# Expert stage: weights' rests times rounded tokens only, in two halves of the array, with the loop body regrouped in pairs

### Which function is being tuned?

```python
def _moe(tokens, router_w, w1, b1, w2, b2):
    ...
    combine = jnp.zeros((N, E), tokens.dtype).at[jnp.arange(N)[:, None], re].set(rw)
    out = tokens
    for e in range(E):
        h = jax.nn.gelu(tokens @ w1[e] + b1[e], approximate=False)
        y = h @ w2[e] + b2[e]
        out = out + combine[:, e:e + 1] * y
    return out
...
h = h + _L0_ffn_ref(_layernorm(h, axis=-1), L0_ffn_router_w, L0_ffn_w1, L0_ffn_b1, L0_ffn_w2, L0_ffn_b2)
```

### What does the change do?

`up_low` is multiplied by the rounded tokens alone (64 rows). Two chunks are done together: chunk 2p uses rows 0 to 63 of the array with `xs[0:D]`, chunk 2p + 1 uses rows 64 to 127 with a copy of the rounded tokens that a new DMA brings there (`x_copy`). The bias product of the down side, in fp32 before, becomes fp32r with the bias split into a rounded part and a rest, and stands with the residual; the gates are loaded twice more for it. On TensorE a body is now: pair 0 of up, spreads 0 and 1, residual and bias, turn_back, down, pair 1 of up, spreads 2 and 3, turn. A pair of up waits until the Gelu of both chunks of the pair before has read `ps_up`. ScalarE copies `ps_down` ahead of chunks 2 and 3, and VectorE does gates 2 and 3 last.

```diff
@@ -235,8 +236,8 @@
...
                      A["L0_ffn_w2"].rearrange("(k two) f c -> (two f) k c", two=2)),
-                    (P["up_bias"][:, :], A["L0_ffn_b1"].rearrange("(k two) f -> (two f) k", two=2)),
-                    (P["down_bias"][0:NE, :], A["L0_ffn_b2"]), (P["down_bias"][NE:2 * NE, :], A["L0_ffn_b2"])]
+                    (P["up_bias"][:, :], A["L0_ffn_b1"].rearrange("(k two) f -> (two f) k", two=2))]
+        weights += [(P["bias_raw"][at + i * NE:at + (i + 1) * NE, D:2 * D], A["L0_ffn_b2"]) for at in (0, GATE_COPY) for i in range(2)]
         assert len(weights) == WEIGHT_LOADS
...
@@ -775,7 +777,18 @@
...
                         pool.wait_ge(sel_cleared, 1)
-                        nc.gpsimd.tensor_copy(P["sel"][0:2 * NE, :], P["sel_raw"][:, :])
+                        nc.gpsimd.tensor_copy(P["sel"][0:2 * NE, :], P["sel_raw"][:, :]).then_inc(sel_cleared, 1)
+                    if t == 6:
+                        pool.wait_ge(sel_cleared, 2)
+                        pool.wait_ge(rstd_ready, t + 1)
+                        nc.gpsimd.tensor_copy(P["down_bias"][:, :], P["bias_raw"][:, :]).then_inc(bias_rounded, 1)
+                    if t == 8:
+                        pool.wait_ge(bias_rounded, 1)
+                        pool.wait_ge(rstd_ready, t + 1)
+                        low = P["down_bias"][GATE_COPY:2 * GATE_COPY, :]
+                        nc.gpsimd.tensor_tensor(low, P["bias_raw"][GATE_COPY:2 * GATE_COPY, :], low.bitcast(F32),
+                                                ALU.subtract).then_inc(bias_rounded, 1)
+                        pool.wait_ge(bias_rounded, 2)
 
...
@@ -920,6 +933,7 @@
...
         gate = [scratch(f"gate_stage{i}", [128, GT], F32R) for i in range(RING)]
+        x_copy = [scratch(f"rounded_again{i}", [128, GT], F32R) for i in range(RING)]
         hidden = scratch("hidden", [128, CH * GT])
...
@@ -959,10 +973,13 @@
...
                         sp.wait_ge(downed, g - (RING - 1))
-                    for i in range(2):
-                        sp.dma_start(gate[r][i * NE:(i + 1) * NE, :].bitcast(F32),
-                                     P["gates"][i, bass.ds(g, 1)].rearrange("o e b t -> (o e) (b t)")
-                                     ).then_inc(gate_loaded[r], 16)
+                    sp.dma_start(x_copy[r][D:2 * D, :].bitcast(F32), P["xs"][0:D, bass.ds(g * GT, GT)].bitcast(F32)
+                                 ).then_inc(inputs_loaded[r], 16)
+                    for at in (0, GATE_COPY):
+                        for i in range(2):
+                            sp.dma_start(gate[r][at + i * NE:at + (i + 1) * NE, :].bitcast(F32),
+                                         P["gates"][i, bass.ds(g, 1)].rearrange("o e b t -> (o e) (b t)")
+                                         ).then_inc(inputs_loaded[r], 16)
 
...
@@ -998,37 +1015,40 @@
...
             def _(pe):
-                def up(g, c, edge):
-                    if at_least(edge, 0, 1) or c >= 2:
-                        pe.wait_ge(activated, g * CH + (c - 1))
+                def up(g, r, p, edge):
+                    if at_least(edge, 0, 1) or p:
+                        pe.wait_ge(activated, g * CH + 2 * p)
+                    if p == 0:
+                        pe.wait_ge(inputs_loaded[r], loads_of(g, r))
                     x = P["xs"][:, bass.ds(g * GT, GT)]
-                    nc.tensor.matmul(ps_up[c % 2][:, 0:GT], P["up_high"][:, c * 128:(c + 1) * 128], x,
-                                     start=True, stop=False)
-                    nc.tensor.matmul(ps_up[c % 2][:, 0:GT], P["up_low"][:, c * 128:(c + 1) * 128], x,
-                                     start=False, stop=True).then_inc(upped, 1)
+                    at = [slice((2 * p + s) * 128, (2 * p + s + 1) * 128) for s in range(2)]
+                    for s in range(2):
+                        nc.tensor.matmul(ps_up[s][:, 0:GT], P["up_high"][:, at[s]], x, start=True, stop=False)
+                    nc.tensor.matmul(ps_up[0][:, 0:GT], P["up_low"][0:D, at[0]], x[0:D, :], start=False,
+                                     stop=True).then_inc(upped, 1)
+                    nc.tensor.matmul(ps_up[1][:, 0:GT], P["up_low"][D:2 * D, at[1]], x_copy[r][D:2 * D, :], start=False,
+                                     stop=True).then_inc(upped, 1)
 
                 def spread(g, r, c, edge):
-                    if c == 0:
-                        pe.wait_ge(gate_loaded[r], loads_of(g, r))
                     if at_least(edge, 0, 1):
...
 
-                def residual(g, edge):
+                def residual(g, r, edge):
                     if at_least(edge, 1, 1):
...
                                      skip_group_check=True)
+                    nc.tensor.matmul(ps_down[:, 0:GH], P["down_bias"][:, :], of_half(gate[r][:, :], 1), start=False,
+                                     stop=False, skip_group_check=True)
                     nc.tensor.matmul(ps_down[0:D, 0:GH], P["stack_ident"][:, D:2 * D], of_half(x, 0), start=False,
                                      stop=False, skip_group_check=True)
+                    nc.tensor.matmul(ps_down[0:D, 0:GH], P["down_bias"][:, D:2 * D], of_half(gate[r][:, :], 0),
+                                     start=False, stop=False, skip_group_check=True)
 
                 def down(g, r, edge):
-                    for s in range(2):
-                        nc.tensor.matmul(ps_down[side(s), 0:GH], P["down_bias"][:, :],
-                                         of_half(gate[r][:, :].bitcast(F32), s), start=False, stop=False,
-                                         skip_group_check=True)
                     for c in range(CH):
...
@@ -1063,19 +1083,23 @@
...
                     q = r % 2
-                    for c in range(CH):
-                        if c == CH // 2 and edge == 3:
-                            pe.wait_ge(updated, 1)
-                            choice_turn(nc, pe, C, P, LAST, late_gates)
-                        if c == CH // 2 and within(edge, 1):
-                            residual(g - 1, edge)
-                        if within(edge, 0):
-                            up(g, c, edge)
-                            spread(g, r, c, edge)
+                    if within(edge, 0):
+                        up(g, r, 0, edge)
+                        spread(g, r, 0, edge)
+                        spread(g, r, 1, edge)
+                    if edge == 3:
+                        pe.wait_ge(updated, 1)
+                        choice_turn(nc, pe, C, P, LAST, late_gates)
+                    if within(edge, 1):
+                        residual(g - 1, (r - 1) % RING, edge)
                     if within(edge, 2):
...
                         down(g - 1, (r - 1) % RING, edge)
+                    if within(edge, 0):
+                        up(g, r, 1, edge)
+                        spread(g, r, 2, edge)
+                        spread(g, r, 3, edge)
                     if within(edge, 4):
...
@@ -1105,14 +1129,14 @@
...
                         norm_square(nc, act, L, g - 3, 1 - q)
-                    if within(edge, 0):
-                        hidden_chunk(g, 2, edge)
-                        hidden_chunk(g, 3, edge)
                     if within(edge, 1):
...
                         nc.scalar.activation(y[1 - q][:, :], ps_down[:, 0:GH], ACT.Copy).then_inc(copied, 1)
+                    if within(edge, 0):
+                        hidden_chunk(g, 2, edge)
+                        hidden_chunk(g, 3, edge)
                     if within(edge, 4):
...
@@ -1136,18 +1160,16 @@
...
                         norm_centre(nc, dve, L, h_at(g - 3), g - 3, 1 - q)
+                    if main:
+                        gate_chunk(g, q, 0, edge)
+                        gate_chunk(g, q, 1, edge)
+                    if edge == 3:
+                        choice_low(nc, dve, C, LAST, late_gates)
                     if scaled:
...
                         norm_scale(nc, dve, L, halves(xn[q][:, :], GB), g - 4, q)
-                    if main:
-                        gate_chunk(g, q, 0, edge)
-                        gate_chunk(g, q, 1, edge)
-                    if edge == 3:
-                        choice_low(nc, dve, C, LAST, late_gates)
-                    if main:
-                        gate_chunk(g, q, 2, edge)
                     if within(edge, 2):
...
@@ -1158,6 +1180,7 @@
...
                     if main:
+                        gate_chunk(g, q, 2, edge)
                         gate_chunk(g, q, 3, edge)
...
@@ -1819,7 +1842,7 @@
...
             router=sb("router", [128, 2 * NE]), stack_ident=sb("stack_ident", [128, 2 * D], F32R),
-            down=sb("down", [128, CH * D]), up_bias=sb("up_bias", [128, CH]), down_bias=sb("down_bias", [128, D]),
+            down=sb("down", [128, CH * D]), up_bias=sb("up_bias", [128, CH]), down_bias=sb("down_bias", [128, 2 * D], F32R),
             sel=sb("sel", [128, CH * 128], F32R),
...
```

More of the change, by code:

```diff
@@ L26 @@
 RING = 4
-WEIGHT_LOADS = 19
+WEIGHT_LOADS = 21
```

(10 more changed lines are left out.)

### Where does the old version spend its time?

How to read it: one execution, slowest core, us unless ns; L and a number is a source line. 1 busy time by engine, 2 the same in 40 slices (tenths; PEclk the granted TensorE clock), 3 DMA queues, 4 the chain that set the end, 5 groups by cost and what they waited for, 6 DMA issues and landing times. The chain is left out here.

```text
span 860.5 us, 19957 instructions
## 1 busy us (share of the span) xinstructions
PE 781.8 (91%) x5634; PEld 575.7 (67%) x5634; DVE 581.1 (68%) x1454; ACT 469.1 (55%) x1096; POOL 220.2 (26%) x342
## 2 busy tenths in 40 slices
PE   6989555899999993999999999999969999999996
PEld 3769555678888871444454444444439999999996
DVE  1886888288888881455555555555555888888886
ACT  4871544356666651555555555555545565555553
POOL 3451744012222234211111111111121232232322
PEclk9999655799999995999999999999998999999999
DMA  9920234212111114222222221222200111111111
GB/s 179 200 28 2 69 88 101 69 28 48 47 46 47 46 48 103 67 61 58 74 61 56 76 60 55 74 64 55 64 15 20 28 29 37 27 27 37 27 28 36
DMA packets 109183, 49.14 MB, mean 57 GB/s; under 512 B 92855, under 2 KB 108299, under 8 KB 109148
## 3 DMA queue, kind: packets, MB, share of 16 engines
q1 hardware_dynamic: 108548, 48.61, 24.4%
q10 hardware_dynamic: 312, 0.08, 0.1%
q0 software_dynamic: 288, 0.02, 0.0%
HBM read 29.01 MB, written 13.37 MB: 49 GB/s over the span
## 5 line engine op out<-in xcount | busy, mean ns | idle before, releaser
L1372 ACT ACTIVATE attn<-at_scores 96x768 f32<-96x768 f32 x128 | 96.3, 802 | 37.9 <-PE at_scores L1296 37.9
L104 POOL TENSOR_TENSOR ln_variance<-ln_power,norm_consts 96x4 f32<-96x4 f32 x64 | 16.1, 252 | 370.6 <-DVE ln_power L98 370.6
L1410 DVE COPY xm<-at_xm 128x384 f32<-128x384 f32 x64 | 35.7, 558 | 105.7 <-PE at_xm L1282 105.7
L1296 PE MATMUL at_scores<-xm,x_scored 64*96 64x384 f32 x512 | 99.4, 507 | 3.4 <-issue 2.7
L1303 PE MATMUL at_ax<-attn,x_tokens 96*64 96x384 f32 x512 | 95.3, 493 | 0.0
L1414 DVE COPY attn_x<-at_ax 128x384 f32<-128x384 f32 x128 | 70.8, 555 | 34.6 <-PE at_ax L1303 31.2
L1130 DVE TENSOR_TENSOR gated<-hidden,ex_gate 128x384 f32<-128x384 f32 x128 | 68.8, 550 | 27.0 <-ACT hidden L1093 15.1
L1611 PE MATMUL la_y<-down_low,hidden_high 128*128 128x256 f32 (+1 forms) x384 | 83.1, 298 | 0.0
L1611 PE MATMUL la_y<-down_high,hidden_high 128*128 128x256 f32 (+1 forms) x384 | 78.3, 286 | 0.4 <-DVE chosen_output L1752 0.4
L1611 PE MATMUL la_y<-down_high,hidden_low 128*128 128x256 f32 (+1 forms) x384 | 78.0, 285 | 0.0
L1093 ACT ACTIVATE hidden<-ex_up,up_bias 128x384 f32<-128x384 f32 x128 | 69.1, 578 | 6.2 <-PE ex_up L1007 4.3
(11 more groups left out here) (187 smaller groups left out, 1729.9 us busy)
## 6 DMA issues: line engine op xcount, KB each, us to landing
x_projected<-xt_dram SPq DMA_DIRECT2D x64, 96.0 KB, 2.4
x_scored<-xt_dram SPq DMA_DIRECT2D x64, 96.0 KB, 2.4
image<-in_x SPq DMA_DIRECT2D x8, 441.0 KB
xs<-ln_high SPq DMA_DIRECT2D x32, 96.0 KB, 2.3
xs<-ln_low SPq DMA_DIRECT2D x32, 96.0 KB, 2.3
xn_dram<-ln_out SPq DMA_DIRECT2D x32, 96.0 KB, 1.7
xt_dram<-ln_turned SPq DMA_DIRECT2D x64, 48.0 KB, 2.0
x_tokens<-xn_dram SPq DMA_DIRECT2D x32, 96.0 KB, 2.0
```

The costliest lines, as they stand in the source:

```text
L1296: last = nc.tensor.matmul(ps_s[b % 2][0:T, bank(s)], x[q][side(s), b * T:(b + 1) * T], mv, start=True, stop=True)
L1372: nc.scalar.activation(attn[b][:, :].rearrange("p (s n) -> p s n", s=2), ps_s[b % 2][0:T, :].rearrange("p (s n) -> p s n", s=2)[:, :, 0:CH ...
L1410: nc.vector.tensor_copy(m[q][:, k * GT:(k + 1) * GT], ps_m[:, bank(0)]).then_inc(even_copied, 1)
```

### How fast was the old version?

| | us |
|---|---|
| time, median of 3 runs (lowest to highest) | 864.51 (864.3 to 864.61) |
| the profiled execution, its own time | 862.32 |
| its span | 860.5 |
| PE busy in the span | 781.8 (91%) |
| DVE busy | 581.1 (68%) |
| ACT busy | 469.1 (55%) |
| first and last `ex_up` matmul of the experts stage start at | 164.4 and 314.3 |
| PE, DVE, ACT busy in the 20 us from 240 to 260, in that stage | 20.00, 16.56, 12.64 |

### What was predicted before the run?

TensorE was taken to bound the stage; its work falls some 0.6 us a group, but a ring through the Gelus makes 5.09 us against 4.82, 0.27 x 31 = 8.4 us slower: 873 us, between 864 and 881.

### Did it help?

The kernel now needs 5.0% more time.

The changed kernel takes 906.05 us (median of 4 runs, 904.18 to 912.13) against 864.4 us for the kernel before on the same chip (863.85 to 864.61): a ratio of 1.0495, 95% interval 1.0446 to 1.0544. It is slower by 41.65 us.

What follows compares the result with a forecast made beforehand.

Steps and rivals of the forecast that it cites:

- the new wait: Experts stage, TensorE: up pair 0 of the next group waits until both Gelus have emptied the two banks, 1.66 us.
- The ring: Experts stage, one group: chain of up pairs, spreads, residual and bias, turn_back, down and Gelu wait sets the period, 5.09 us.
- The halves save two of twelve product slots, 0.39 us a group: Up products on TensorE: two of twelve matmuls, 0.19 us each, vanish if the halves of the array run together.
- Pair 0 of the next group waits for both Gelus of pair 1: Between groups on TensorE: low product to Gelu 0.51, two Gelus 1.05, TensorE on about 0.1 later, 1.66 us.
- The period is 5.09 us: One group after the change: 5.09 us against 4.82 before, 0.27 x 31 = 8.4 us slower.
- The period before was 4.82 us: One group of the kernel before: 254.74 - 249.92 = 4.82 us, with about 31 such periods.
- The extra DMAs add little: Added loads of the stage: together with GpSimd's bias copies they add little to the kernel time; no separate size given.
- VectorE and ScalarE fit in the period: Experts stage: both engines do the same work as before and fit in the 5.09 us of a group.
- The bias in fp32r: Down side on TensorE: the bias falls from 0.37 us to two short fp32r products, 0.18 us.

### Why was the prediction wrong?

The direction and the mechanism of the new wait were right: slower, and by a ring through the Gelus. The ring is the closed chain that sets the period of a group: pair 0 of the up products, the spreads, residual and bias, turn_back and down, pair 1, then the wait until ScalarE has taken the Gelu of both its chunks. The size was not right: 873 us with a range up to 881 was forecast, 906.05 us was measured, against 864.4 us before.

- **The halves save two of twelve product slots, 0.39 us a group: wrong, and this is the step that failed.** The two low products of a pair do start together, but the switches between products over 128 rows and over 64 rows were put at nothing, and they cost more than the two slots. (The 0.19 us a slot is a mean of six, the first of which stood behind a break and took 0.28; the slots without a break take 0.17 to 0.18.) A pair of chunks with its spreads takes 1.37 us with halves and 1.16 us with the low products over all 128 rows, one after the other. With the full rows put back alone the kernel took 890.9 us and a group 5.435 us, against 906.05 and 5.835. With the half rows alone in the kernel before, 64 rows chunk by chunk and nothing else changed, it took 907.1 us (one run) and a group 6.203 us in place of 4.773: 0.18 us for each of eight switches. Where products over 64 rows follow each other, in the attention stage, they show no such cost. This fits what the Trainium skill states in "TensorEngine Tiling (Array Packing)", Key Properties, that "Changing tiling mode (not just tile) drains the TensorE". Of the switch of rows the traces agree, with 0.18 us. The Trainium skill, in "TensorEngine Tiling (Array Packing)", Available Configurations, lists 128 rows by 64 columns, with two tiles, as a mode of its own, and the traces agree in part. The down products, in fp32, use the two halves of the columns side by side, 0.01 us apart; behind their last pair the first high product starts after 0.26 us and the second after another 0.28, where 0.16 and 0.18 stand without a change, so leaving them costs 0.2 us, in the kernel after and in the variants with pairs alike. A single product of 64 columns between products of 128 columns showed no cost, 0.09 us from start to start; whether it counts as a change of mode no trace shows.
- **Pair 0 of the next group waits for both Gelus of pair 1: right.** The interval from the low product to the next high one was put at 1.66 us and measured at 1.75. Pair 1 had only two spreads and the turn behind it, and TensorE stood idle for 0.60 us. Moving the residual and bias products into this wait gave 894.9 us and 5.473 us a group; letting the first product wait for its own bank alone gave 896.8 us and 5.548.
- **The period is 5.09 us: too small, 5.835 measured.** Each term of the ring that crosses a switch was mis-sized, and these make 0.58 of the missing 0.74 us. From the first high product to the low one 0.39 was put and 0.55 measured, twice; from the low product through two spreads 0.58 and 0.84. The rest is the longer wait (0.09), down (1.45 for 1.41) and residual with bias (0.38 for 0.35). Those of one body sum to 5.82, and every second body takes 5.9; why, was not followed.
- **The period before was 4.82 us: slightly off.** One body was read; 27 of them average 4.773. That is 1.5 us over the stage.
- **The extra DMAs add little: right in the steady part, wrong at the start.** Pair 0 now waits for all five loads of its group before its first product. It started 2.6 us later (167.00 against 164.42), TensorE stood idle for 2.0 us ahead of it, and the clock stayed at 0.50 for ten microseconds. Doubling the warm-up, so that TensorE was busy until then, gave the first pair the full clock and took 3.2 us from the 10.9 between first product and first finished group. In the profiled execution of the changed kernel the start costs 6.1 us. It is no fixed price: with the full rows put back, after the same wait, the clock came back at about 170 us and the same stretch took 8.0 us in place of 10.9.
- **VectorE and ScalarE fit in the period: right.** With the full rows, the residual and bias products moved into the wait, and one wait per bank, all together, the kernel took 871.2 us and a group 4.756 us in spite of their new order.

The main cause of the outcome is the longer period, 1.06 us a group and 32.9 of the 41.65 us, made by two things together: switches of the array's rows, 0.40 us a group more than the two saved slots give, and a ring through two Gelus that leaves TensorE idle, which the two edits of order and wait cut by 0.36 and 0.29. Undoing all three took 1.08 us, the whole of it. The bias in fp32r was not measured alone; its two products take 0.20 us in the trace where the fp32 one took 0.37, so it gives back an estimated 0.17 us a group. The start accounts for 6.1 us more. Groups 1 to 3 add about 1.5 us, and these go with the clock, which reads 0.66 between 190 and 195 us: with the longer warm-up, where it read 1.00 there, groups 1 to 3 took 1.9 us more than three periods, as in the kernel before, in place of 3.4. About 1 us of the difference lies behind the stage and was not followed.

### What carries over to other kernels?

Two 64-row products that share one slot are worth it only when enough of them follow each other: count the switches between row shapes, at about 0.18 us each here, against the one slot of 0.17 us that each pair saves. By these two numbers a single pair between full products loses, and an estimated three pairs, one behind the other, are needed to gain; no run tried that. When two PSUM banks are filled and emptied together, look at both intervals between fills: each must hold the whole emptying (here 1.75 us from the last product to the next), and work should be shared out so that neither interval is short. Adding loads to the first wait of a stage can cost twice if TensorE goes idle on it, once for the wait and again for the clock.

### What did the runs show of the hardware?

- A switch between products over 128 rows and over 64 rows costs 0.18 us (eight of them, 1.43 us a group), also when nothing waits and the clock is 1.00. Products over 64 rows that follow each other do not pay it: pairs of 384 columns start 0.32 us apart.
- Leaving products that use both halves of the columns side by side cost 0.2 us as well (0.26 and 0.28 us from start to start, where 0.16 and 0.18 stand without the change). A single product of 64 columns between products of 128, over all rows, showed none (0.09 us from start to start).
- Two products over the two halves of the rows start within 0.01 us of each other and take 0.43 to 0.44 us side by side, as long as one product over all rows took right behind a break (0.44).
- TensorE was idle for 2.0 us before the stage, after 2.9 us of products at half clock, and the clock stayed at 0.50 for the next ten microseconds although it was busy for 4.79 of the 5 us from 170 on. With 5.46 us of products in place of 2.90 and no such idle time the first pair ran at 1.00. After the same 2.9 us of products and 1.90 us idle, another run was back at full clock at about 170 us, and one after 1.93 us idle ran its first pair at full clock and then fell to half: the stretch at half clock differs from run to run.
